# The last projection of a fused layer: 1536 of its 2048 output columns by seven products in place of eight

### What does this kernel compute?

```python
x = x + attn(layernorm(x))            # 16 heads, linear attention, Wq Wk Wv Wo: 2048 x 2048
h = silu(ln(x) @ W1.T) * (ln(x) @ W3.T)   # W1, W3: 8192 x 2048
h = fwht(h)                           # Walsh-Hadamard transform over the 8192, scaled by 1/sqrt(8192)
x = x + h @ W2.T                      # W2: 2048 x 8192; x is 4 x 2048 tokens x 2048
```

### What does the change do?

The first quarter (512 columns) stays as it was. For the other 1536 columns the product is cut in two along three dimensions (even and odd tile of a pair, first and second half of the tokens, two blocks of 128 columns), and each 2 by 2 by 2 product is made of seven products by Winograd's scheme. ScalarE and VectorE make seven combined forms of the activations (`x1`, `y1`, `S1`, `S2`, `S3`, `S4`, `y2`); here the last butterfly level is taken from the activations too, and no longer moved into W2. VectorE makes four differences of weight blocks (`T1` to `T4`). Since seven sets of forms for all 64 tiles don't fit, the hidden dimension is cut into four segments of eight pairs of tiles; there are 24 rounds (four segments by six blocks of 256 columns), each of seven products of 32 matmuls of 128 columns. The tiles of the last three segments are stored to HBM and read back in pieces. After each round, ScalarE and VectorE combine the seven banks in seven steps, and GpSimd issues two adding transfers of 512 KB into the output in HBM, where the residual rows for these columns were put in the beginning. The diff, cut to its core:

```diff
+DP = 512
+SEGS, PAIRS, BLOCKS = 4, 8, (D - DP) // 256
+ROUNDS = SEGS * BLOCKS
+SEG_QUADS = [[0, 1, 2, 3]] + [[15 - 4 * g - i for i in range(4)] for g in range(3)]
+PIECES = [q for quads in SEG_QUADS[1:] for q in quads]
+RESIDENT = [q for q in range(16) if 4 * q not in AWAY]
+ALSO_STORED = [4 * q + e for q in RESIDENT if q in PIECES for e in (0, 2)]
+ALSO_STORED.sort(key=COMPLETE_AT.get)
...
+FORMS = ("x1", "y1", "S2", "S4", "y2", "S3")
+FORM_OPS = len(FORMS)
+FORM_STEPS = [0, 5, 5, 5, 5, 4]
+PRODUCTS = (("x1", "B11"), ("y1", "B21"), ("S4", "B22"), ("S2", "T2"), ("S1", "T1"), ("S3", "T3"), ("y2", "T4"))
+FREED_BY_ADD = [None, 1, 4, 2, 6, 5, 7]
...
+            e.dma_start(out=x1_h.ap()[c], in_=xbl[c % 3][:, 0:DP]).then_inc(s(f"x1_stored{c % 3}"), 16)
+            e.dma_start(out=out_h.ap()[c][:, DP:D], in_=xbl[c % 3][:, DP:D]).then_inc(s(f"x1_stored{c % 3}"), 16)
...
+        for c in ALSO_STORED:
+            e.wait_ge(s("butterflies"), COMPLETE_AT[c])
+            e.dma_start(out=away_h.ap()[:, away_row(c) * T:(away_row(c) + 1) * T],
+                        in_=hid[:, row(SLOT_OF[c])]).then_inc(s("evens_stored"), 16)
...
+        for q in PIECES:
+            e.wait_ge(s("butterflies"), GROUP_DONE.get(q, PAIRS_UPTO[63]))
+            for c in (4 * q + 1, 4 * q + 3):
+                e.dma_start(out=away_h.ap()[:, away_row(c) * T:(away_row(c) + 1) * T],
+                            in_=hid[:, row(SLOT_OF[c])]).then_inc(s("odds_stored"), 16)
...
+            e.wait_ge(s("out_added"), t + 1)
+            e.dma_start(out=out_h.ap()[t][:, 0:DP], in_=xo[t][:, :]).then_inc(s(f"out_stored{t // 2}"), 16)
+        e.wait_ge(s("out_mm"), 8)
+        e.wait_ge(s("evens_stored"), 16 * len(ALSO_STORED))
+        e.wait_ge(s("odds_stored"), 32 * len(PIECES))
+        e.wait_ge(s("formed0"), FORM_OPS * PAIRS)
+        e.wait_ge(s("doubled0"), PAIRS)
+        for k in range(len(PIECES)):
+            if k >= 3:
+                e.wait_ge(s("formed"), FORM_OPS * (k - 2))
+                e.wait_ge(s("doubled"), k - 2)
+            e.dma_start(out=rb[k % 3][:, :], in_=away_h.ap()[:, 4 * k * T:4 * (k + 1) * T]).then_inc(s(f"piece_landed{k % 3}"), 16)
+        for t in range(4):
+            e.wait_ge(s(f"out_stored{t}"), 32)
+        for par in range(2):
+            e.wait_ge(s(f"upper_added{par}"), 16 * ROUNDS // 2)
+            e.wait_ge(s(f"lower_added{par}"), 16 * ROUNDS // 2)
...
+                n = 7 * i + j
+                if n < 8:
+                    e.wait_ge(s("out_added"), n + 1)
+                else:
+                    before, jj = (n - 8) // 7, (n - 8) % 7
+                    if jj:
+                        e.wait_ge(s("out_sum"), 7 * before + FREED_BY_ADD[jj])
                     else:
...
+                        e.wait_ge(s("snapped"), before + 1)
+                if i % BLOCKS == 0:
+                    wait_form(e, seg, a)
+                if j == 0:
+                    e.wait_ge(s(f"w2s_landed{i % 2}"), 32 * (i // 2 + 1))
+                if b[0] == "T":
+                    e.wait_ge(s("w_formed"), 4 * i + int(b[1]))
+                    rhs, r0 = tb[i % 2], (int(b[1]) - 1) * 1024
+                else:
+                    rhs, r0 = wr[i % 2], ("B11", "B12", "B21", "B22").index(b) * 1024
+                lhs = forms[seg % 2][a]
+                for t in range(4):
+                    for k in range(PAIRS):
+                        mm = e.matmul(sb[n % 8][:, t * 128:(t + 1) * 128],
+                                      lhs[:, k * 512 + t * 128:k * 512 + (t + 1) * 128],
+                                      rhs[:, r0 + k * 128:r0 + (k + 1) * 128], start=(k == 0), stop=(k == PAIRS - 1))
+                mm.then_inc(s("s2_mm"), 1)
...
+        e.wait_ge(s("block_mm"), 8)
+        for p in range(PAIRS):
+            a = 4 * SEG_QUADS[0][p // 2] + 2 * (p % 2)
+            e.activation(out=forms[0]["S1"][:, p * 512:(p + 1) * 512],
+                         in_=hid[:, SLOT_OF[a] * T + 512:(SLOT_OF[a] + 1) * T], func=AF.Copy,
+                         scale=2.0).then_inc(s("doubled0"), 1)
+        piece = 0
+        for i in range(ROUNDS):
+            seg = i // BLOCKS
+            e.wait_ge(s("s2_mm"), 7 * i + 1)
+            if i:
+                e.wait_ge(s("out_sum"), 7 * (i - 1) + 2)
+            else:
+                e.wait_ge(s("out_mm"), 8)
+            e.activation(out=c_1[:, :], in_=sb[7 * i % 8][:, :], func=AF.Copy, scale=OUTSCALE).then_inc(s("snapped"), 1)
+            if seg + 1 < SEGS and i % BLOCKS < 4:
+                if seg and i % BLOCKS == 0:
+                    e.wait_ge(s("s2_mm"), 7 * BLOCKS * seg)
+                e.wait_ge(s(f"piece_landed{piece % 3}"), 16 * (piece // 3 + 1))
+                e.activation(out=forms[(seg + 1) % 2]["S1"][:, piece % 4 * 1024:(piece % 4 + 1) * 1024].rearrange(
+                    "p (k w) -> p k w", w=512),
+                    in_=rb[piece % 3][:, 0:2 * T].rearrange("p (k w) -> p k w", w=T)[:, :, 512:1024], func=AF.Copy,
+                    scale=2.0).then_inc(s("doubled"), 1)
+                piece += 1
...
+        def form(f, at, name, a1, a2, b1, b2, sem, done):
+            cols = slice(at[0], at[1])
+            def o(n):
+                v = f[n][:, cols]
+                return v.rearrange("p (k w) -> p k w", w=512) if at[1] - at[0] > 512 else v
+            i = FORMS.index(name)
+            if name in ("S2", "S4"):
+                e.wait_ge(s(sem), done + i)
+            if name == "S3":
+                e.wait_ge(s(sem), done + 5)
+            out, p, q, op = {"x1": (o("x1"), a1, b1, ALU.add), "y1": (o("y1"), a1, b1, ALU.subtract),
+                             "S2": (o("S2"), o("S1"), o("x1"), ALU.subtract),
+                             "S4": (o("S4"), o("y1"), o("S2"), ALU.subtract),
+                             "y2": (o("y2"), a2, b2, ALU.subtract),
+                             "S3": (o("S3"), o("y2"), o("S2"), ALU.subtract)}[name]
+            e.tensor_tensor(out, p, q, op).then_inc(s(sem), 1)
+        def form_first(p, name):
+            q = SEG_QUADS[0][p // 2]
+            ra, rb_ = SLOT_OF[4 * q + 2 * (p % 2)] * T, SLOT_OF[4 * q + 2 * (p % 2) + 1] * T
+            if name == "S2":
+                e.wait_ge(s("doubled0"), p + 1)
+            form(forms[0], (p * 512, (p + 1) * 512), name, hid[:, ra:ra + 512], hid[:, ra + 512:ra + T],
+                 hid[:, rb_:rb_ + 512], hid[:, rb_ + 512:rb_ + T], "formed0", FORM_OPS * p)
+        def form_piece(k, name):
+            seg = k // 4 + 1
+            v = rb[k % 3][:, :].rearrange("p (k w) -> p k w", w=T)
+            if name == "x1":
+                if k % 4 == 0 and seg > 1:
+                    e.wait_ge(s("s2_mm"), 7 * BLOCKS * (seg - 1))
+                e.wait_ge(s(f"piece_landed{k % 3}"), 16 * (k // 3 + 1))
+            if name == "S2":
+                e.wait_ge(s("doubled"), k + 1)
+            form(forms[seg % 2], (k % 4 * 1024, (k % 4 + 1) * 1024), name, v[:, 0:2, 0:512], v[:, 0:2, 512:1024],
+                 v[:, 2:4, 0:512], v[:, 2:4, 512:1024], "formed", FORM_OPS * k)
+        def form_w2(i, j):
+            b11, b12_, b21, b22 = [wr[i % 2][:, m * 1024:(m + 1) * 1024] for m in range(4)]
+            t1_, t2_, t3_, t4_ = [tb[i % 2][:, m * 1024:(m + 1) * 1024] for m in range(4)]
+            if j == 0:
+                e.wait_ge(s(f"w2s_landed{i % 2}"), 32 * (i // 2 + 1))
+                if i >= 2:
+                    e.wait_ge(s("s2_mm"), 7 * (i - 1))
+                else:
+                    e.wait_ge(s("block_mm"), (10, 14)[i])
+            else:
+                e.wait_ge(s("w_formed"), 4 * i + (1, 1, 1, 2)[j])
+            out, p, q = ((t1_, b12_, b11), (t2_, b22, t1_), (t3_, b22, b12_), (t4_, t2_, b21))[j]
+            e.tensor_sub(out, p, q).then_inc(s("w_formed"), 1)
+        def out_sum(i, j):
+            p1, p2, p3, p6, p5, p7, p4 = [sb[(7 * i + m) % 8] for m in range(7)]
+            up, low = [o[i % 2][:, :].rearrange("p (t w) -> p t w", w=256) for o in (oa, ob)]
+            e.wait_ge(s("s2_mm"), 7 * i + (2, 4, 5, 5, 6, 6, 7)[j])
+            if j == 0:
+                e.wait_ge(s("snapped"), i + 1)
+                if i >= 2:
+                    e.wait_ge(s(f"upper_added{i % 2}"), 16 * (i // 2))
+                else:
+                    e.wait_ge(s(f"out_stored{2 * i}"), 32)
+            if j == 5:
+                if i >= 2:
+                    e.wait_ge(s(f"lower_added{i % 2}"), 16 * (i // 2))
+                else:
+                    e.wait_ge(s(f"out_stored{2 * i + 1}"), 32)
+            if j >= 2:
+                e.wait_ge(s("out_sum"), 7 * i + (2, 3, 2, 5, 5)[j - 2])
+            def v(x):
+                return x[:, :].rearrange("p (t w) -> p t w", w=128)
+            out, p, k, q = ((up[:, :, 0:128], v(p2), OUTSCALE, v(c_1)), (v(u_2), v(p6), OUTSCALE, v(c_1)),
+                            (v(u_4), v(p5), OUTSCALE, v(u_2)), (up[:, :, 128:256], v(p3), OUTSCALE, v(u_4)),
```

(180 more changed lines are left out.)

40 lines of the change are left out of this document (13 added, 27 removed).

### What does the profiler show before the change?

The page is one execution under the profiler, slowest core; times in us unless marked ns, Lnnn a source line. Parts: engine busy times, 40 slices in busy tenths (PEclk is TensorE's granted clock), DMA queues, the critical chain, the costliest instruction groups (busy, mean ns, idle before and its releaser), DMA issues.

```text
span 2035.8 us, 29054 instructions; the slowest of 8 cores (2031.9 to 2035.8 us)
## 1 busy us (share of the span) xinstructions
PE 1983.1 (97%) x9776; PEld 923.5 (45%) x9776; DVE 1155.9 (57%) x2106; ACT 401.5 (20%) x698; POOL 141.0 (7%) x270
## 2 busy tenths in 40 slices
PE   5999999999999999999999999999998999999999
PEld 2445445445445444444444444444443444444444
DVE  4556444345345446788898788888864662121221
ACT  4653104104104221222222222222211000000000
POOL 0001010010001001000000000000100110000000
PEclk8999999999999999999999999999998999999999
DMA  9725424344257846444444456544457875475661
GB/s 231 202 69 99 76 50 75 53 68 73 37 87 156 240 149 117 87 87 87 87 87 84 83 112 137 104 83 83 84 113 156 155 125 124 78 140 94 120 118 42
DMA packets 109151, 216.47 MB, mean 106 GB/s; under 512 B 58192, under 2 KB 58320, under 8 KB 104272
## 3 DMA queue, kind: packets, MB, share of 16 engines
q0 software_dynamic: 37920, 137.90, 39.1%
q1 hardware_dynamic: 71088, 76.71, 13.5%
HBM read 315.24 MB, written 23.07 MB: 166 GB/s over the span
## 4 chain that ended last, share of the span: by engine, by line
PE 94%; DMA 3%; ACT 1%; issue 1%; DVE 1%; SPq 0%; DVEq 0%; POOL 0%; ACTq 0%; POOLq 0%
PE sb L630 34%; PE pj L553 26%; PE pout L739 21%; PE pj L580 5%; PE pg L597 2%; PE pl L597 2%; PE pg L609 1%; DMA xa<-xr 1%; DMA wb<-w_t 1%; DMA raw<-w_t 1%; ACT xna L760 1%; PE ptr L538 1%; ACT preX L773 0%; PE pkv L488 0%; PE po L525 0%
## 5 line engine op out<-in xcount | busy, mean ns | idle before, releaser
L630 PE MATMUL sb<-actX,wst 128*128 128x512 bf16 x1392 | 319.5, 379 | 0.0
L739 PE MATMUL pout<-wsum,hid 128*128 128x512 bf16 x1024 | 284.2, 379 | 2.6 <-DVE wsum L1067 1.3
L739 PE MATMUL pout<-wdif,hid 128*128 128x512 bf16 x1024 | 283.8, 379 | 0.0
L630 PEld LDWEIGHTS sb<-actX,wst 128*128 128x128 bf16 x1392 | 136.2, 98 | 164.2
L1067 DVE TENSOR_TENSOR wsum<-raw 128x1024 bf16<-128x1024 bf16 x64 | 44.2, 690 | 251.9 <-PE pout L739 235.0
L739 PEld LDWEIGHTS pout<-wsum,hid 128*128 128x128 bf16 x1024 | 100.0, 98 | 123.9 <-issue 3.5
L739 PEld LDWEIGHTS pout<-wdif,hid 128*128 128x128 bf16 x1024 | 100.2, 98 | 120.8
L933 DVE TENSOR_TENSOR t<-pj,cosT 128x256 f32<-128x256 f32 x96 | 40.8, 425 | 176.2 <-ACT Kt L812 132.5
L553 PE MATMUL pj<-wA,preX 128*128 128x512 bf16 x512 | 118.0, 391 | 8.5 <-ACT preX L773 5.7
L553 PE MATMUL pj<-wB,actX 128*128 128x512 bf16 x512 | 115.7, 379 | 0.0
L553 PE MATMUL pj<-wB,preX 128*128 128x512 bf16 x512 | 115.6, 379 | 0.0
(11 more groups left out here) (115 smaller groups left out, 2252.6 us busy)
## 6 DMA issues: line engine op xcount, KB each, us to landing
wst<-w_t POOLq DMA_DIRECT2D x116, 512.0 KB, 8.2
raw<-w_t POOLq DMA_DIRECT2D x68, 512.0 KB, 6.8
xa<-xr SPq DMA_DIRECT2D x16, 1024.0 KB, 11.7
wA<-wk POOLq DMA_DIRECT2D x16, 512.0 KB, 13.1
wB<-wv POOLq DMA_DIRECT2D x16, 512.0 KB, 12.3
wC<-wq POOLq DMA_DIRECT2D x16, 512.0 KB, 20.9
xb<-xr SPq DMA_DIRECT2D x8, 1024.0 KB, 6.4
x_s<-xb SPq DMA_DIRECT2D x8, 1024.0 KB, 5.4
```

Of the source, the lines that this page charges most:

```text
L630: mm = e.matmul(st_ring[n % 6][:, :], w[:, w0 + k * 128:w0 + (k + 1) * 128], xs[k], start=(k == 0), stop=(k == 7))
L739: mm = e.matmul(pout[t][:, :], hid[:, h0_ + t * 128:h0_ + (t + 1) * 128], w, start=(blk == 0 and j == 0), stop=(blk == 15 and j == 3))
```

### How fast was the old version?

| | |
|---|---|
| time, median of 3 | 2037.34 us (2036.82 to 2038.05) |
| the profiled execution: span of its slowest core | 2035.8 us (all cores: 2031.9 to 2035.8) |
| mean granted TensorE clock of the cores | 0.993 to 0.995 |
| PE busy | 1983.1 us (97%), 9776 matmuls |
| DVE busy | 1155.9 us (57%) |
| ACT busy | 401.5 us (20%) |
| matmuls of the W2 product (L739) | 2048 |
| HBM | 315.24 MB read, 23.07 MB written |

### Did it help?

New time over old: 1.0145, so slower.

The changed kernel took 2062.6 to 2075.8 us in four of six executions, and the kernel before beside it 2037.24 us (median of 6). The ratio is 1.0145 (95% interval 1.0118 to 1.0172). The kernel is slower by some 1.5%, where 1.2% less had been forecast.

A forecast was written before the change was run, and what follows sets the result against it. The prediction took TensorE to bound the W2 stage: 2037 us before, less 30 for fewer matmuls, plus 2 for junctions and 4 for the end, gave 2013 us, range 2002 to 2048.

The forecast's parts named there:

- The stage is bound by TensorE: W2 product stage: TensorE busy without a gap; 5376 narrow matmuls at 56 ns take 301 us instead of 330.
- VectorE fits in the round: Seven-product rounds: VectorE's sums, weight differences and forms take 11.0 us of 12.5, though a late transfer could show.
- 2 us for the junctions: First forms and the first sum into a freed bank, at the stage's two junctions, together add 2 us.
- 4 us for a longer end: After the last matmul: a sum and a 512 KB adding transfer add about 4 us to the present 4.7.
- The sum, 2037 - 30 + 2 + 4 = 2013 us: Whole kernel: time before, less the matmul gain, plus junctions and longer end; chance of faster 0.71.
- the strongest way to a slower kernel: Round's transfers in the queue: weights 5.8 us plus adding 11.5, 17.3 in all, ending near 2130 us; slower overall 0.25.
- The condition for fitting: Transfers of a round: an adding price half of 11.5 us just fits under the matmuls' 12.5 us.

### Why was the prediction wrong?

**The main cause.** The stage of the seven-product rounds (24 rounds, 1536 output columns) ran out of DMA engine time. In a mean round the transfers took some 16 us of the 16 DMA engines (14.5 us for weights and adding transfers, 1.7 us for pieces of activations), more than the 12.5 us that TensorE needs, so TensorE waited for the weights of the round (35.5 us in all on the fastest core) and came back from the longer waits at half clock. With only the addition taken out of the output transfers (same bytes, same queue, same places) the kernel took 2016 to 2020 us and TensorE had no such wait; with the output transfers left out it took 2012.8 us; with them kept and the weights loaded for two rounds only, 2011 to 2012 us. The changed kernel took 2062.6 to 2075.8 us, against 2037 us before. The engines' time is read from the times of the packets; whether a packet spends it in the engine or in the memory behind it, which all eight cores use at once, no run here separates.

**The prices.** Over 300 us of the stage (1700 to 2000 us), as share of the software queue q0 times 300 us, divided by the rounds that its megabytes make up (1 MiB for the weights of a round, 1 MiB for its output):

- weights alone: 44.0% for 23.07 MB, 132 us over 22.0 rounds, 6.0 us a round;
- adding transfers alone: 69.6% for 24.12 MB, 209 us over 23.0 rounds, 9.1 us;
- weights and plain writes: 72.4% for 46.67 MB, 217 us over 22.3 rounds, 9.8 us, which leaves 3.8 us for the plain write;
- weights and adding transfers, with 3 of the 12 pieces of activations read back: 102.4% for 42.78 MB, 307 us over 20.4 rounds, 15.1 us, which is the sum of 6.0 and 9.1.

An adding MiB so costs 2.4 plain ones. Weights and adding transfers make 15.1 us a round, 362 us in 24 rounds, and the 12 pieces of activations some 3.4 us each (44 us for 13.45 MB with little else on the hardware queue), 41 us more. Against these 403 us stand 300 us of matmuls. The stage took 349.5 us on the fastest core and not 403: packets overlap a little (DMA share up to 1.10), the first two rounds' weights come before it and the last additions behind it, and in the changed kernel itself a round takes 14.5 us of q0 (90.6% for 39.34 MB).

**Step by step.**

- *"The stage is bound by TensorE, and 5376 narrow matmuls with weights of their own run at 56 ns, 301 us instead of 330."* The pace was right: with output transfers and most weights left out 900 of them start in 50 us, 55.6 ns each, for over 250 us on end, as 16 in a row in attention had shown. The whole stage then takes 300.3 us on every core. But in the changed kernel the stage is not bound by TensorE. The Trainium skill, "TensorE: Matmul & The Clock Gate", section "Back-to-back issue gap", puts a sustained stream of weight load and matmul at 128 columns at about 81 ns, and 56 ns for the isolated gap; here the measurement differs from the first and agrees with the second, and decides. By that page's 81 ns the 5376 matmuls would have taken an estimated 435 us.
- *"VectorE fits in the round."* Right: in the trace it never held TensorE up, and with the output transfers left out it was busy 77 of 100 us where TensorE was busy 99.6.
- *"2 us for the junctions and 4 us for a longer end."* Both sizes came out near enough. The first product starts at 1695.3 to 1703.3 us on the eight cores, 1700.6 in the mean. In the kernel before, 1536 matmuls of 215 ns counted back from the last one lead to 1697.0 to 1701.5 us, 1699.0 in the mean, so the junctions cost at most some 2 us, less than the cores differ. From the last matmul to the end there are 8.5 us on the slowest core instead of 4.7. That the adding transfer makes these 4 us is not shown: with the output transfers left out there are 8.0 us, and with plain ones 5.5.
- *The sum, 2037 - 30 + 2 + 4 = 2013 us.* This is the time of the kernel without the adding transfers (2012.8 us). What failed is the step that put the transfers at nothing in the sum. They had been named as the strongest way to a slower kernel, at 5.8 us a round for the weights and 11.5 us for the addition, which gave 2130 us, and a price half as high was said to fit. The weights take 6.0 us, as priced. The addition takes 9.1 us, 2.4 times the 3.8 us of a plain write, and not twice 5.8: less than priced, and still too much, as with the weights it makes 15.1 us against 12.5. The condition for fitting was wrong too, since the piece reads, 12 MiB, were not in it: at 5.8 us for the addition they bring the round to 13.3 us (12 times 3.4 us over 24 rounds are 1.7 us). With 9 of them left out the kernel took 2045.2 us, so these 9 are worth some 20 us. The way to a slower kernel was so the right one, and the kernel ended 28 us above the one before and not 93.
- *What a wait costs.* The prediction had no term for this. On the fastest core the stage has 349.5 us, 49.2 us more than the 300.3 us without waits. Of these TensorE idles 36.8 us. Each of the six waits of 3.4 to 5.9 us was followed by 32 matmuls that spanned 3.18 to 3.57 us in place of 1.95 us, and twice the next 32 were slow too; the five waits of 0.3 to 2.6 us were followed by none. Together these slow matmuls took 9.7 us more. Most of the other 2.7 us lies in how idle time is counted, from the modelled end of a matmul, 0.16 us after the next could have started, at 15 gaps. Each microsecond of waiting so cost about 1.3. Two of the waits and what came behind them (start, us, engine, operation, wait before it):

```profile
1853.15 3.57 PE L816 MATMUL sb<-wr,fb_x 128*128 128x128 bf16 x32 [4.53 <-DMA wr<-w_s]
1856.52 2.58 PE L816 MATMUL sb<-wr,fb_y 128*128 128x128 bf16 x32
...
1883.18 1.95 PE L816 MATMUL sb<-wr,fa_x 128*128 128x128 bf16 x32 [2.64 <-DMA wr<-w_s]
```

**The slowest core.** In the profiled execution of the changed kernel two of the eight cores, 4 and 5, were granted 0.81 of the clock, between its two levels, from about 1886 to 2048 us: 65.6 ns a matmul, and no wait for weights in that time. A round of 224 such matmuls takes 14.7 us, about what its transfers take (14.5 us of q0, see the prices), which agrees with the main cause. Core 5 ended 7 us behind the next slowest core. Its timeline (start, us, engine, operation) from its last wait on, then a window of core 4:

```profile
1877.19 3.57 PE L816 MATMUL sb<-wr,fb_x 128*128 128x128 bf16 x32 [8.52 <-DMA wr<-w_s]
1880.56 1.99 PE L816 MATMUL sb<-wr,fb_y 128*128 128x128 bf16 x32
1882.39 1.95 PE L816 MATMUL sb<-wr,fb_S 128*128 128x128 bf16 x32
...
1894.42 2.27 PE L816 MATMUL sb<-wr,fa_y 128*128 128x128 bf16 x32
...
1886.00:2000.00 114.00, 114.00 (x1741) 114.00 (x1739) 71.55 (x111) 7.42 (x11) 28.59 (x32) 0.81 1.06 159
```

1.95 us for 32 matmuls becomes 2.27. This is not the main cause: three other executions took 2062.6 to 2065.4 us with mean clocks of 0.983 to 0.988 on all cores. In the profiled execution of the kernel with the same matmuls, no output transfers and weights for two rounds only, the clock stayed at 1.00 in the stage. What brings the level of 0.81 about stays open.

### What carries over to other kernels?

A change that turns one sum in PSUM into several partial sums in HBM pays in DMA time: price every transfer of the new stage, the spills and reads back too, in DMA engine time per round, and compare the total with the round of the engine that you hope stays the limit. An adding transfer counts here as 2.4 plain ones (9.1 us a MiB against 3.8). Two loads that each fit can together be too much: 6.0 us of weights and 9.1 us of adding transfers each fit in a round of 12.5 us, and their sum does not. This is found by taking each away in turn.

### What did the hardware show beyond that?

- An adding transfer of 1 MiB in stretches of 1 KB takes 9.1 us of the 16 engines, a plain write of the same 3.8 us. The Trainium skill, "Collectives: The Full Stack", section "The bandwidth ceiling: the fold count and why AG ≠ RS ≠ AR", says of ReduceScatter, whose transfers between cores add too, that it is slower because the add needs two source reads, and that its rate is half that of the copy. The direction agrees. The factor here is 2.4 and not 2, and that a second read makes it is not shown by any run here.
- With the stretches 4 KB long and elsewhere in the output, a round of q0 took 81.3% of 300 us over 14.7 rounds, 16.6 us; less 6.0 us of weights that is 10.6 us for the addition, and the kernel took 2141.7 and 2148.4 us. Why longer stretches were not cheaper stays open.
- The reads that an adding transfer makes of its destination are not in the profile's count of HBM bytes: it has 321.54 MB read with the adding transfers and without them, while the bytes written go from 49.28 to 24.12 MB.
- Matmuls of 128 columns with new weights each run at 55.6 ns for hundreds of microseconds. Their weight loads, 98 ns each by the trace, are longer than this, so they overlap the matmuls and one another.
